# Zero rows that make short matmuls full height, and a new order of the first tile, in a one-core recommendation tower

**Profiler page.** One profiled execution on the slowest core, in us unless ns is written; L12 is line 12 of the kernel. 1 busy time (PEld: TensorE's weight loads), 2 busy tenths in 40 slices (PEclk: granted clock), 3 DMA queues, 4 the chain that ended last, 5 costly groups with the idle time before them and its releaser, 6 DMA issues.

```text
span 1263.4 us, 14118 instructions
## 1 busy us (share of the span) xinstructions
PE 1223.0 (97%) x3892; PEld 726.9 (58%) x3892; DVE 1073.3 (85%) x694; ACT 781.2 (62%) x866; POOL 964.5 (76%) x484
## 2 busy tenths in 40 slices
PE   3869999999999999999999999999999999999999
PEld 1436565566566556556555556656556656555665
DVE  2749898888989988889898888989888898998872
ACT  2436666666666766666666666666766666676673
POOL 6378988888888888888988888898888888874540
PEclk9979999999999999999999999999999999999999
DMA  7955556665555666555556665555666545465000
GB/s 194 239 136 131 122 123 156 152 141 127 121 132 117 148 152 154 127 124 129 120 131 156 152 139 123 123 127 118 156 152 144 129 119 133 114 145 149 6 0 1
DMA packets 61228, 163.03 MB, mean 129 GB/s; under 512 B 16546, under 2 KB 33986, under 8 KB 48931
## 3 DMA queue, kind: packets, MB, share of 16 engines
q1 hardware_dynamic: 50978, 160.29, 52.6%
q0 software_dynamic: 10240, 2.64, 2.0%
HBM read 158.67 MB, written 4.20 MB: 129 GB/s over the span
## 4 chain that ended last, share of the span: by engine, by line
PE 94%; POOL 3%; issue 2%; DMA 0%; DVE 0%; SPq 0%; POOLq 0%
PE ps L703 48%; PE ps L708 14%; PE ps L709 13%; PE ps L710 13%; POOL gathered L316 3%; PE ps L693 2%; PE ps L692 1%; POOL pool_lo L302 1%; PE ps L753 0%; PE ps L766 0%; PE ps L767 0%; PE ps L755 0%; PE ps L768 0%; PE ps L754 0%; PE ps L776 0%
## 5 line engine op out<-in xcount | busy, mean ns | idle before, releaser
L520 DVE TENSOR_TENSOR prod<-x_spread,ps 128x2048 f32<-128x2048 f32 (+1 forms) x416 | 723.4, 1790 | 135.1 <-ACT ps L801 106.4
L302 POOL TENSOR_TENSOR pool_lo<-prod,pool_hi 128x2048 fp32r<-128x2048 f32 x128 | 586.1, 4592 | 177.4 <-ACT pool_hi L804 176.9
L703 PE MATMUL ps<-prod,w_sb 128*128 128x512 f32 x1408 | 635.3, 596 | 3.9 <-DVE prod L520 3.9
L703 PEld LDWEIGHTS ps<-prod,w_sb 128*128 128x128 f32 x1408 | 264.3, 190 | 284.9 <-issue 262.3
L316 POOL DMA_INDIRECT gathered<-table,rows_sb x320 | 322.5, 1008 | 85.4 <-issue 80.3
L801 ACT ACTIVATE ps<-ps,b_sb 32x512 f32<-32x512 f32 (+1 forms) x384 | 248.1, 646 | 168.7 <-PE ps L693 148.1
L804 ACT ACTIVATE pool_hi<-prod 128x2048 fp32r<-128x2048 f32 x128 | 244.8, 1913 | 132.6 <-DVE prod L520 132.6
L708 PE MATMUL ps<-pool_lo,w_hi 128*128 128x512 f32 x512 | 234.1, 457 | 12.5 <-POOL pool_lo L302 12.5
L709 PE MATMUL ps<-pool_hi,w_lo 128*128 128x512 f32 x512 | 201.1, 393 | 0.0
L710 PE MATMUL ps<-pool_hi,w_hi 128*128 128x512 f32 x512 | 200.8, 392 | 0.0
L804 ACT ACTIVATE own_hi<-prod 128x1536 fp32r<-128x1536 f32 x64 | 108.7, 1698 | 81.8 <-DVE prod L520 81.8
(11 more groups left out here) (57 smaller groups left out, 502.8 us busy)
## 6 DMA issues: line engine op xcount, KB each, us to landing
x_spread<-x_rows SPq DMA_DIRECT2D x256, 256.0 KB, 5.7
x_rot<-x_rows SPq DMA_DIRECT2D x32, 768.0 KB, 7.9
x_rot<-x_rows SPq DMA_DIRECT2D x32, 576.0 KB, 5.0
x_spread<-x_rows SPq DMA_DIRECT2D x128, 128.0 KB, 2.7
x_rot<-x_rows SPq DMA_DIRECT2D x32, 256.0 KB, 8.4
x_rep<-x_rows SPq DMA_DIRECT2D x32, 192.0 KB, 2.9
x_rot<-x_rows SPq DMA_DIRECT2D x32, 192.0 KB, 5.2
gathered<-table,rows_sb POOLq DMA_INDIRECT x320, 6.4
```

What stands on the lines that cost most here:

```text
L302: nc.gpsimd.tensor_tensor(pool_lo[:, i, 0:end - first, :], prod[:, slot(t, unit), 0:end - first, :], pool_hi[:, i, 0:end - first, :].bitca ...
L520: last = nc.vector.tensor_tensor(prod[0:rows, slot(t, unit), c - first:c - first + m, :], left(rows, c, m), right(rows, c, m), ALU.mult)
L703: mm = nc.tensor.matmul(out_ps, w_native[rows, c - native_first, :], prod[rows, slot(t, unit), c - first, :], start=begin, stop=finish)
```

**Starting point.**

- median of three runs: 1265.18 us (1264.0 to 1266.49)
- the profiled execution: 1265.24 us, span 1263.4 us
- TensorE busy: 1223.0 us (97%)
- VectorE busy: 1073.3 us (85%)
- GpSimd busy: 964.5 us (76%)
- ScalarE busy: 781.2 us (62%)
- the chain that ended last: TensorE 94%, GpSimd 3%, issue 2%
- TensorE busy between 21 and 76 us: 37.97 of 55 us

**Task.**

```
x0 = stack of tbl_f[ids[:, f]]            # 1024 x 39 x 16
xk = x0
for k in 0, 1, 2:
    z  = relu(einsum('bhd,bkd,hks->bsd', x0, xk, w_k) + b_k)   # 128 outputs
    xk = z[:, :64];  direct_k = z[:, 64:]                      # layer 2: all 128 are direct
z = sum of the direct outputs over the 16 dims                 # 1024 x 256
h = relu(concat(z, dense_ctx) @ W_top1 + b_top1)               # 272 -> 512
h = relu(h @ W_top2 + b_top2)
y = h @ W_top3
```

**Patch.** The low weights of the 64-row chunks (`ws_lo`) get 64 more rows of zeros, and the second matmul of a stacked chunk reads all 128 rows of `stacked`. The context's tiles of the top layer (48 rows) are made 128 rows high; GpSimd sets both to zero in the last turn. In the prologue GpSimd makes the third tile's gathers ahead of the low parts of 1b and 1d, the split unit 0a is contracted ahead of the native 0b with its low part made first, and one more idle-filling matmul stands ahead of them.

```diff
-TAKEN = (["0b", "0a", "1a", "1b", "1c", "1e", "1d", "1s"],
+TAKEN = (["0a", "0b", "1a", "1b", "1c", "1e", "1d", "1s"],
...
-        ws_lo = sb("ws_lo", [HALF, 2, SIZE], F32R)
+        ws_lo = sb("ws_lo", [P, 2, SIZE], F32R)
...
-        ctx_parts = sb("ctx_parts", [3 * CTX, BATCH], F32R)
-        wt1c_parts = sb("wt1c_parts", [3 * CTX, H1], F32R)
+        ctx_parts = sb("ctx_parts", [P, BATCH], F32R)
+        wt1c_parts = sb("wt1c_parts", [P, H1], F32R)
...
             look_up(2, 0)
+            gather(2, 0, 0, SLOTS)
             low_parts(START, "1b")
-            gather(2, 0, 0, SLOTS)
+            low_parts(START, "1d")
             rows_free(3, 1)
             look_up(3, 1)
-            low_parts(START, "1d")
             gather(3, 1, 0, EARLY)
...
+            pool.wait_ge(prod_ready, count(FORMED, TILES - 2, "0b"))
+            nc.gpsimd.memset(wt1c_parts[:, :].bitcast(F32), 0.0).then_inc(top_zeroed, 1)
+            nc.gpsimd.memset(ctx_parts[:, :].bitcast(F32), 0.0).then_inc(top_zeroed, 1)
...
+            nc.vector.memset(ws_lo[HALF:P].bitcast(F32), 0.0).then_inc(wlo_ready, 1)
...
-                    if unit == "0a" and t is not START:
+                    if unit == "0a" and t is START:
+                        low_parts(t, "0a")
+                    elif unit == "0a":
                         stacked_low_parts(t)
-                low_parts(t, "0a")
+                if t is not START:
+                    low_parts(t, "0a")
...
-                    mm = nc.tensor.matmul(out_ps, ws_lo[:, layer - 1, :], stacked[0:HALF, :], start=False, stop=stop)
+                    mm = nc.tensor.matmul(out_ps, ws_lo[:, layer - 1, :], stacked[:, :], start=False, stop=stop)
...
-            keep_busy(9)
+            keep_busy(10)
...
-                act.wait_ge(used[OWN], count(TAKEN, t, "0a", [OWN]))
+                if t is START:
+                    act.wait_ge(used[NATIVE], count(TAKEN, t, "0b", [NATIVE]))
+                else:
+                    act.wait_ge(used[OWN], count(TAKEN, t, "0a", [OWN]))
```

More of the change, by code:

```diff
@@ L277, in tower @@
         z_lo_ready = sem("z_lo_ready")
+        top_zeroed = sem("top_zeroed")
         top_hi_ready = sem("top_hi_ready")
@@ L360, in _ @@
                 low_parts(t, "1d")
-            with pool.Fori(TILES - 3, TILES - 1) as t:
+            with pool.Fori(TILES - 3, TILES - 2) as t:
                 for unit in POOL_LOWS[1]:
                     low_parts(t, unit)
+            pool.wait_ge(prod_ready, count(FORMED, TILES - 2, "0b"))
+            nc.gpsimd.memset(wt1c_parts[:, :].bitcast(F32), 0.0).then_inc(top_zeroed, 1)
+            nc.gpsimd.memset(ctx_parts[:, :].bitcast(F32), 0.0).then_inc(top_zeroed, 1)
+            for unit in POOL_LOWS[1]:
+                low_parts(TILES - 2, unit)
             for unit in POOL_LOWS[2]:
@@ L480, in _ @@
             nc.vector.tensor_tensor(w0_sb[:], w0_sb[:], w0b_staged, ALU.add).then_inc(w0_ready, 1)
-            for i, (w, w_hi, w_lo) in enumerate(((w0_sb[:, 0:SPLIT[0], :], w0_hi, w0_lo),
-                                                 (w1_staged, w1_hi, w1_lo), (w2_staged, w2_hi, w2_lo),
-                                                 (ws_staged[0:HALF], ws_hi[0:HALF], ws_lo))):
+            for i, (w, w_hi, w_lo) in enumerate(((w0_sb[:, 0:SPLIT[0], :], w0_hi[:], w0_lo[:]),
+                                                 (w1_staged, w1_hi[:], w1_lo[:]), (w2_staged, w2_hi[:], w2_lo[:]),
+                                                 (ws_staged[0:HALF], ws_hi[0:HALF], ws_lo[0:HALF]))):
                 dve.wait_ge(whi_ready, i + 1)
-                nc.vector.tensor_tensor(w_lo[:], w, w_hi[:].bitcast(F32), ALU.subtract).then_inc(wlo_ready, 1)
-            dve.wait_ge(wlo_ready, 4)
+                nc.vector.tensor_tensor(w_lo, w, w_hi.bitcast(F32), ALU.subtract).then_inc(wlo_ready, 1)
+            nc.vector.memset(ws_lo[HALF:P].bitcast(F32), 0.0).then_inc(wlo_ready, 1)
+            dve.wait_ge(wlo_ready, 5)
             def products(t, unit, chunk_rows, left, right, half=None):
@@ L713, in _ @@
             pe.wait_ge(w0_ready, 1)
-            pe.wait_ge(wlo_ready, 4)
+            pe.wait_ge(wlo_ready, 5)
             pe.wait_ge(w1_loaded, 32)
@@ L919, in _ @@
             act.wait_ge(top_loaded, 16 * TOP_LOADS)
+            act.wait_ge(top_zeroed, 2)
             copy(wt1c_hi, wt1c_sb[:]).then_inc(top_hi_ready, 1)
-            copy(ctx_parts[:, :], ctx_sb[:]).then_inc(top_hi_ready, 1)
+            copy(ctx_parts[0:3 * CTX, :], ctx_sb[:]).then_inc(top_hi_ready, 1)
             act.wait_ge(top_lo_ready, 1)
```

**Outcome.** Change in run time: -2.9%.

The kernel takes 1228.8 us (median of four runs, 1226.99 to 1230.47) against 1265.6 us before on the same chip. The ratio is 0.971, with a 95% interval of 0.9691 to 0.9729: 36.8 us less. The profiled execution took 1230.47 us, the slowest of the four, with a span of 1228.7 us.

The account below looks back on a forecast made before the run. The prediction took TensorE, busy for 97% of the span, to bound the kernel. It summed 19 us from the turns, 3 from the tail and 18 from the prologue to 40 us, and predicted 1224 us, between 1214 and 1235.

Parts of the forecast that it names:

- The narrow matmul costs 0.40 us too much: On TensorE's chain, the 64-row matmul takes 0.42 us and the next 0.43, against 0.23; 64 of them, up to 25.6 us.
- Of these 0.8 us a turn only 0.6 arrive: In the loop, time regained behind 1s lengthens TensorE's wait for GpSimd's low part at 2d; 31 x 0.6 = 19 us arrive.
- About 3 us from the context's 48-row matmuls: In the tail, making the 8 narrow context matmuls full height gives up to 3.2 us, counted as 3.
- 11.7 us from the gathers ahead of the low parts in the prologue: In the prologue, ten gathers moved ahead of 1b let 1d's low part follow at once, by about 60 us: 11.7 us.
- 2.5 us more because the matmuls of 1d run at the high clock: In the prologue, without the long idle, 1d's matmuls run at 0.23 instead of 0.43 us: near 2.5 us more.
- 3.9 us from the split unit first in layer 0: In the prologue, layer 0 ends near 39.3 us instead of 43.2, where ScalarE starts on it: 3.9 us.
- 18 were summed: The prologue's terms, 11.7, 3.9 and near 2.5 us, together give about 18 us.

**Why the prediction was right, and where it missed.**

The forecast was 1224 us, in a range of 1214 to 1235, and 1228.8 us was measured, 36.8 us less than before. The terms of the forecast add up to 40 us, which by itself would give 1225. The main cause of the gain is the 64-row matmul made full height, and next to it the new order on GpSimd in the prologue. With the 64-row matmul put back alone, the kernel took 18.6 us more; with GpSimd's order in the prologue put back alone, 11.1 us more. (1s and 2s are the units with the 64-row chunk; of 2b, 2d, 1b and 1d GpSimd makes the low parts; a turn is one pass of the loop, and the prologue is what lies ahead of the first 1s.)

- *The narrow matmul costs 0.40 us too much, half on it and half on the matmul behind it.* Right. With zeros added, the matmul's record fell from 492 to 388 ns, and the weight loads around it run back to back, where the 64-row load had waited 0.35 us.
- *Of these 0.8 us a turn only 0.6 arrive, because the 0.2 us behind 1s turn into a longer wait for GpSimd at 2d.* Right in mechanism and size: from ScalarE's first step behind 1s to the weight load of 2d pass 18.62 us before and 18.63 after, so the chain of other engines is unchanged; the turn went from 36.53 to 35.97 us, 0.56 less, and TensorE's loss at 2d from 0.19 to 0.42 us. With two gathers taken out from between GpSimd's low parts of 2b and 2d, and put into its idle time before 2b, the loss vanished and the turn fell to 35.52 us, 1.01 less than before the change: the 0.8 us and the old loss of 0.19 together. The kernel then took 0.9588 of the time before, about 15 us less than the changed one, 12.4 of them behind the prologue.
- *About 3 us from the context's 48-row matmuls.* Too high, as far as it is known; it was not run by itself. The kernel with the 64-row matmul put back but the context padded needed 1180.2 us from its first 1s to the end, against 1182.0 us before, which leaves 1.8 us for it.
- *11.7 us from the gathers ahead of the low parts in the prologue, and 2.5 us more because the matmuls of 1d run at the high clock.* Right. The idle time of 11.7 us before 1d is gone, the granted clock between 53 us and the first 1s is 1.00 instead of 0.76 of full speed (2.4 GHz), and with that order put back alone TensorE idled 11.70 us there again. The kernel then took only 11.1 us more, not 14.2. The traces show why that can be: with the order put back the first 1s came at 79.0 us, against 64.4 to 64.8 in four kernels with the whole new prologue (14.2 to 14.6 us), but 68.0 in the changed kernel's profile, where the first data were late.
- *3.9 us from the split unit first in layer 0.* This term was mis-sized: the order did what was forecast, but the data did not come when they had come before. The forecast had ScalarE start behind layer 0 at 39.3 us, 11.0 us after the time at which the first products started in the kernel before, 28.3. In five kernels with the split unit first ScalarE started 11.1 to 11.4 us after the first products (14.9 before), but the products started at 28.8 to 29.8 us and ScalarE at 40.2 to 40.9: 2.3 to 3.0 us earlier than before, not 3.9. In the changed kernel's profile the products started at 31.87, since their data came later still; TensorE then idled 2.80 us between its filling matmuls and the unit, its next matmuls ran at half the clock (granted 0.50 between 37.8 and 40.3 us, 0.43 us from one matmul to the next for 0.23), and ScalarE began at 44.41, 1.2 us later than before. So in this execution the prologue gained 13.4 us where 18 were summed. With the order of layer 0 put back alone, the time was 0.9707 of before, not to be told from the changed kernel's 0.971, so on the average of runs this gain isn't shown. Only one of the changed kernel's four runs was profiled, so whether its data were late in the others isn't shown either.

That the first data came late has two parts in the trace. One gather of the first tile took 2.52 us, where its neighbours took 0.94, and the loads of the first tile were issued 1.6 us later than before (23.10 for 21.51); the loads then took 2 us longer. The gather seems to have been held by VectorE: it started at 12.84 us, 0.04 us into a subtraction on VectorE of 1.76 us, and ended 0.8 us behind it. In the kernel before, the gather caught by the same subtraction started at 14.05 us, 0.55 us ahead of its end, and took 1.36 us. Which gather is caught, and how early, differs from kernel to kernel. Why the loads took longer stays open.

**What to carry to other kernels.**

A chunk with fewer rows than 128 can be cheaper with rows of zeros: when a single narrow matmul stands in a dense stream of full-height ones, look at the weight loads on both sides of it. Before counting a gain on the busiest engine in full, look whether that engine already waits for another one within the same loop; what is given back ahead of such a wait only lengthens it, and taking work out of the other engine's path there may be worth nearly as much: here 18.6 us for the full-height matmul and about 15 more for two gathers moved ahead. A gain read from one trace at the start of a kernel is no firmer than the arrival of the data it starts from.

**What was not expected of the hardware.**

Single gathers on GpSimd vary much, and VectorE seems to hold them. The usual gather takes 0.94 us, but single ones took 1.4 to 2.8 us. In the eight traces of this case 312 gathers took more than 1.1 us, and every one of them had started while VectorE ran an operation with both inputs in SBUF (a subtraction for low parts, or the addition on the first weights) and ended 0.75 to 0.9 us behind the end of that operation. None of the gathers that started during VectorE's products, which read one input from PSUM, took more than 1.1 us. That VectorE's operation is the cause fits all of them, but no run moved that operation to test it.

And an engine can be on the path and hide it: in the changed kernel GpSimd is 79% busy and TensorE 97%, yet moving two gathers of 0.95 us each within GpSimd's own order gave 12 us in the turns one way and cost 9 us the other.
